# Sixteen chunk buffers, stores on the Pool queue and roots on ScalarE at the end of the last expert

### What is the reference?

```python
x = _layernorm(x + linear_attention(x))            # [8, 2048, 1024]
logits = einsum('bsh,eh->bse', x, Wg)
G, I = top_k(swapaxes(softmax(logits), 1, 2), 512) # each of 8 experts takes 512 tokens
ex = take_along_axis(x, I)
h1 = gelu(einsum('bekh,ehf->bekf', ex, W1) + b1)   # 1024 -> 4096
out = G * (einsum('bekf,efh->bekh', h1, W2) + b2)  # 4096 -> 1024
new_x = zeros.at[I].add(out)
x = _layernorm(x + new_x)                          # (v - mean) / sqrt(var + 1e-5)
```

### What was edited?

Each of the 16 chunks gets a buffer of its own, 14 of them in ring slots of the last expert's pieces 115 to 121, loaded by SyncE as TensorE is done with the piece. Stores are issued by the Pool queue. VectorE does chunks 0 to 3 before it waits for the gathered rows, with the old chain of small operations for the inverse root, four chunks at a time; chunks 4 to 15 get it from ScalarE (Ln, then Exp), each chunk applied after the statistics of the next. `adds(e - 1)` moves ahead of a weight piece's load. `HOLD` is empty.

```diff
+        for gi in range(115, 122):
+            fb += [rsf(gi % RING, 0, 1024), rsf(gi % RING, 1024, 2048)]
...
+            sync.wait_ge(s_add, 64 * 7)
+            for c in range(NCH):
+                if c >= 2 and c % 2 == 0:
+                    k = c // 2 + 2
+                    if k < 8:
+                        sync.wait_ge(s_h, 32 * 7 + 4 * (k + 1))
+                    else:
+                        sync.wait_ge(s_wp, 6 * 7 + k - 7)
+                sync.dma_start(out=fb[c], in_=x1acc[128 * c:128 * (c + 1), :]
+                               ).then_inc(s_fld[c], 16)
...
-                wload(gi)
                 if k == 0 and e > 0:
                     adds(e - 1)
...
+                if gi not in HOLD:
+                    wload(gi)
...
-            for i in range(NFB):
-                gpsimd.wait_ge(s_fst[i], 16 * ((NCH + NFB - 1 - i) // NFB))
+            for c in range(NCH):
+                gpsimd.wait_ge(s_fn, c + 1)
+                gpsimd.dma_start(out=out_d[128 * c:128 * (c + 1), :],
+                                 in_=fb[c]).then_inc(s_fst, 16)
+            gpsimd.wait_ge(s_fst, 16 * NCH)
...
+            def fstat(c):
+                vector.wait_ge(s_fld[c], 16)
+                if c >= 8:
+                    vector.wait_ge(s_fv, c - 7)
+                dv(vector.bn_stats(fst[:, c % 4, 0:6], fb[c][:, 0:512]))
+                dv(vector.bn_stats(fst[:, c % 4, 6:12], fb[c][:, 512:1024]))
+                if c < 4:
+                    dv(vector.bn_aggr(fmv[:, c, :], fst[:, c % 4, :]))
+                else:
+                    vector.bn_aggr(fmv[:, c, :], fst[:, c % 4, :]).then_inc(s_fv, 1)
...
+            def fapply(c):
+                if c < 4:
+                    rs = fy[:, c:c + 1]
+                else:
+                    vector.wait_ge(s_fr, 2 * (c - 4) + 2)
+                    rs = frs[:, c, 1:2]
+                vector.tensor_scalar(fb[c], fb[c], fmv[:, c, 0:1], rs,
+                                     ALU.subtract, ALU.mult).then_inc(s_fn, 1)
...
                 if e == 7:
+                    for c in range(4):
+                        fstat(c)
+                    frsqrt4()
+                    for c in range(4):
+                        fapply(c)
                     vector.wait_ge(s_row, 64)
...
-                    for p in range(6):
-                        fstats(p)
+                    fstat(4)
+                    for c in range(5, 12):
+                        fstat(c)
+                        fapply(c - 1)
+                    fapply(11)
...
                     if e == 7 and hh == 0:
-                        fstats(6)
-                        fstats(7)
+                        fstat(12)
+                        for c in range(13, NCH):
+                            fstat(c)
+                            fapply(c - 1)
+                        fapply(NCH - 1)
...
                 else:
+                    for c in range(4, NCH):
+                        scalar.wait_ge(s_fv, c - 3)
+                        scalar.activation(frs[:, c, 0:1], fmv[:, c, 1:2], AF.Ln,
+                                          bias=EPSC).then_inc(s_fr, 1)
+                        scalar.wait_ge(s_fr, 2 * (c - 4) + 1)
+                        scalar.activation(frs[:, c, 1:2], frs[:, c, 0:1], AF.Exp,
+                                          scale=-0.5).then_inc(s_fr, 1)
```

More of the change, by code:

```diff
@@ L26 @@
 NPC = 16
-NFB = 10
+HOLD = ()
 MAGIC = float(0x5F3759DF)
@@ L139, in build_program @@
         G = sb("G", [128, E, 4], F32)
[L140 to L145, removed]
+        fst = sb("fst", [128, 4, 12], F32)
+        fmv = sb("fmv", [128, NCH, 2], F32)
+        fvt = sb("fvt", [128, 4], F32)
+        fy = sb("fy", [128, 4], F32)
+        ft = sb("ft", [128, 4], F32)
+        fi = sb("fi", [128, 4], I32)
+        frs = sb("frs", [128, NCH, 2], F32)
         rst = sb("rst", [128, 4, 12], F32)
@@ L182, in build_program @@
         fb = [xgf[:, 0:1024], xgf[:, 1024:2048]]
-        for i in (11, 12, 0, 1):
-            fb += [rsf(i, 0, 1024), rsf(i, 1024, 2048)]
-        fb_piece = [None, 115, 116, 117, 118]
+        for gi in range(115, 122):
+            fb += [rsf(gi % RING, 0, 1024), rsf(gi % RING, 1024, 2048)]
         TRIU = cb[:, C_TRIU:C_TRIU + 128]
@@ L223, in build_program @@
         s_row = sem("s_row")
-        s_fld = [sem(f"s_fld{i}") for i in range(NFB)]
-        s_fst = [sem(f"s_fst{i}") for i in range(NFB)]
+        s_fld = [sem(f"s_fld{i}") for i in range(NCH)]
+        s_fst = sem("s_fst")
+        s_fv = sem("s_fv")
+        s_fr = sem("s_fr")
         s_fin = sem("s_fin")
@@ L422, in _ @@
                 e, k = divmod(gi - RING, NPC)
-                wload(gi)
                 if k == 0 and e > 0:
                     adds(e - 1)
+                    if e == 7:
+                        for gh in HOLD:
+                            wload(gh)
+                if gi not in HOLD:
+                    wload(gi)
                 if e == 0 and k == 10:
@@ L1010, in _, with frsqrt4 @@
             picked(1)
[L1012 to L1020, removed]
+            def fstat(c):
[8 more added lines that the diff above has]
+                    vector.bn_aggr(fmv[:, c, :], fst[:, c % 4, :]).then_inc(s_fv, 1)
+            def frsqrt4():
+                dv(vector.tensor_scalar_add(fvt[:].unsqueeze(2), fmv[:, 0:4, 1:2], EPS))
                 dv(vector.tensor_single_scalar(fi[:], fvt[:].bitcast(I32), 1,
```

### Where does the old version spend its time?

The page is one execution under the profiler, slowest core; times in us unless marked ns, Lnnn a source line. Parts: engine busy times, 40 slices in busy tenths (PEclk is TensorE's granted clock), DMA queues, the critical chain, the costliest instruction groups (busy, mean ns, idle before and its releaser), DMA issues.

```text
span 1239.9 us, 14400 instructions; the slowest of 8 cores (1227.1 to 1239.9 us)
## 1 busy us (share of the span) xinstructions
PE 1044.3 (84%) x5250; PEld 528.2 (43%) x5250; DVE 281.5 (23%) x793; ACT 286.7 (23%) x447; POOL 247.2 (20%) x351
## 2 busy tenths in 40 slices
PE   3979903899999999999999999999999999970050
PEld 2768802344444444444444444444444444430020
DVE  2364362641200120011002001200110010045563
ACT  2232201330242034113402420341133024100001
POOL 1311121112151132113211411331132112100001
PEclk8675555999999999999999999999999999995575
DMA  9983279679999999999999999999999999825432
GB/s 274 188 197 127 108 136 180 108 135 163 171 156 181 172 160 163 188 165 162 185 172 171 165 181 170 172 162 180 172 170 163 182 170 164 177 84 178 136 119 102
DMA packets 55800, 201.86 MB, mean 163 GB/s; under 512 B 6564, under 2 KB 7076, under 8 KB 55220
## 3 DMA queue, kind: packets, MB, share of 16 engines
q0 software_dynamic: 44976, 162.16, 77.6%
q1 hardware_dynamic: 10756, 38.80, 9.0%
HBM read 298.05 MB, written 37.75 MB: 271 GB/s over the span
## 4 chain that ended last, share of the span: by engine, by line
PE 74%; DVE 10%; DMA 5%; issue 4%; another core or an unknown queue 3%; ACT 1%; DVEq 1%; POOL 0%; SPq 0%; ACTq 0%; POOLq 0%
PE yA L610 32%; PE yB L652 16%; PE yA L652 8%; PE b L652 8%; PE b L520 4%; DMA ring<-x1acc 2%; DVE cmp L988 1%; PE b L554 1%; DMA outsb<-x1acc,idx 1%; PE b L454 1%; DVE fst L1017 1%; PE yB L514 1%; DMA exg<-x1b,idx 1%; PE yA L514 1%
## 5 line engine op out<-in xcount | busy, mean ns | idle before, releaser
L610 PE MATMUL yA<-exg,ring 128*128 128x512 bf16 x2048 | 450.0, 380 | 1.2 <-DVE exg L970 1.1
L610 PEld LDWEIGHTS yA<-exg,ring 128*128 128x128 bf16 x2048 | 199.4, 98 | 240.6 <-issue 3.2
L652 PE MATMUL yB<-ring,h 128*128 128x512 bf16 x1024 | 233.6, 382 | 73.0 <-DVE outsb L1070 73.0
L1170 ACT ACTIVATE h<-yA,b1f 128x512 bf16<-128x512 f32 x256 | 175.9, 687 | 290.1 <-PE yA L610 289.9
L357 POOL DMA_DIRECT2D ring<-w x128 | 73.0, 570 | 637.9 <-PE yA L610 290.1
L652 PEld LDWEIGHTS yB<-ring,h 128*128 128x128 bf16 x1024 | 100.6, 98 | 195.9 <-issue 77.1
L652 PE MATMUL b<-ring,h 128*128 128x512 bf16 x512 | 115.7, 379 | 0.0
L652 PE MATMUL yA<-ring,h 128*128 128x512 bf16 x512 | 115.2, 379 | 0.0
L1070 DVE SCALAR_TENSOR_TENSOR outsb<-yB,G,gb 128x512 f32<-128x512 f32 x28 | 21.0, 751 | 395.3 <-PE yB L652 381.6
L1190 ACT ACTIVATE gb<-b2bc,G 128x512 f32<-128x512 f32 x56 | 38.7, 716 | 170.2 <-DVE outsb L1070 170.2
L652 PEld LDWEIGHTS b<-ring,h 128*128 128x128 bf16 x512 | 50.1, 98 | 60.4
(11 more groups left out here) (199 smaller groups left out, 614.1 us busy)
## 6 DMA issues: line engine op xcount, KB each, us to landing
ring<-w POOLq DMA_DIRECT2D x256, 512.0 KB, 26.1
x1acc<-ring SPq DMA_DIRECT2D x16, 512.0 KB, 2.9
ring<-x1acc SPq DMA_DIRECT2D x12, 512.0 KB, 5.7
out<-ring SPq DMA_DIRECT2D x12, 512.0 KB, 3.2
h<-x SPq DMA_DIRECT2D x2, 2048.0 KB, 15.0
x1b<-ring SPq DMA_DIRECT2D x16, 256.0 KB, 2.2
outsb<-x SPq DMA_DIRECT2D x1, 2048.0 KB, 25.7
exg<-x SPq DMA_DIRECT2D x1, 2048.0 KB, 31.5
```

Source lines behind the costliest of these rows:

```text
L610: mm = tensor.matmul(o, wt[:, k, 128 * (kk % 4):128 * (kk % 4 + 1)], exT[:, k, :], start=(k == 0), stop=(k == 7))
L652: mm_ = tensor.matmul(bank[s], h1[:, 512 * (8 * q + f) + 128 * s:512 * (8 * q + f) + 128 * (s + 1)], wt[:, f, :], start=(q == 0 and f == 0 ...
L1170: scalar.activation(h1[:, 512 * kk:512 * (kk + 1)], yA[:, 512 * (kk % 2):512 * (kk % 2) + 512], AF.Gelu_apprx_tanh, bias=b1f[:, kk, e:e + ...
```

### How long did it take before?

| what | value |
| --- | --- |
| median of 3 runs (range) | 1247.56 us (1246.74 to 1250.59) |
| profiled execution: time, span of slowest core | 1241.66 us, 1239.9 us |
| PE, DVE, ACT busy over the span | 84%, 23%, 23% |
| PE busy in 1100-1110, 1110-1180, 1180-1190, 1190-1200 us | 9.24, 0, 7.71, 8.91 us |
| DVE busy in 1110-1180 us | 40.3 us |
| mean rate of all DMA queues | 163 GB/s |

### What was predicted before the run?

VectorE bounds the last expert's end: rows 1096, bias to 1101, eight chunks to 1124, evictions to 1131, four chunks to 1143, tail to 1169 against 1239.9, 71 us less. Predicted 1177 us, range 1164 to 1197.

### Faster or slower?

Change in run time: -5.0%.

The changed kernel takes 1188.19 us (median) against 1249.01 us for the kernel before, measured again beside it: a ratio of 0.9504, 95% interval 0.9471 to 0.9537. The forecast was 1177 us in a range of 1164 to 1197. One of its four runs fell into a slower state, in which one die shows a lower clock (1255.88 us); the ratios here compare fast runs alone. The profiled execution took 1189.03 us, with a span of 1187.2 us on its slowest core, core 0; in the profile before, the slowest was core 3.

The account below looks back on a forecast made before the run.

Parts of the forecast that it names:

- VectorE holds TensorE up at the end: End of the last expert: VectorE is the bound, and TensorE waits 73.0 us for its first eviction.
- The load round trip and the root's operations leave VectorE's stretch: Final layernorm: each pair's store, load and landing goes; the root's 5.1 us a pair moves to ScalarE.
- eight chunks were put at 23 us: Final layernorm after the bias: eight chunks at about 2.9 us each with gaps make 23 us, from 1101 to 1124.
- four at 12: Final layernorm after the four evictions: four more chunks take 12 us, from 1131 to 1143.
- the tail at 26: End of the kernel: the tail, 27.2 us before, takes 26 us without its table load, ending at 1169.
- The tail's table load is gone: Tail of the kernel: its table load falls out, so 27.2 us become 26.
- Four early chunks fit into the 84 us: Before the last expert's row gather: four layernorm chunks are done in VectorE's 84 us of idling.
- Rows ready at 1096 us: Last expert: the gathered rows are ready at 1096 us; with 4.9 us of bias, VectorE is at 1101.
- the forecast end of 1169: End of the summed chain on the trace's clock: 1169 us against 1239.9, 71 us less.
- loads and stores would keep up with each other: Final layernorm: 16.8 MB of loads and stores over some 70 us should just keep up; otherwise some gain returns.
- The scatter-adds are issued one weight piece earlier: Scatter-adds, landing late with 44.1 us of waiting: issuing them one weight piece earlier gains at most a few us.
- The rival: Seven experts: earlier adds starve TensorE some 8 us each, contention leaves 50 us of gain; 1254 us; slower: 0.03.

### Why it came out 61 us faster, and what of the forecast missed

The kernel went from 1249.01 to 1188.19 us, ratio 0.9504 (0.9471 to 0.9537). The main cause is VectorE's work between the bias of the last expert's rows and the end of the program: 143.6 us before, 67.0 after, as means over eight cores, while the bias itself starts 16 us later than before. That is -76.6 + 16.2 = -60.4 us in the mean of the cores, against -60.8 in the medians.

Where the 76.6 us lay was shown by putting parts of the change back. With the small operations of the roots back on VectorE the stretch was 103.2 us: 36.2 us are the roots, a table load of 1.3 us in ScalarE's tail among them. With also the stores back between the loads on SyncE it was 115.9: 12.7 us are waits for loads (15.5 with that edit alone). The remaining 27.7 us up to the kernel before are the size of two of its pairs of chunks, 13.96 us each, which the change does ahead of the stretch; in the changed kernel, where a chunk costs less, moving these four chunks back behind the bias cost 15.9 us. That these 27.7 us are the early chunks alone is argued from the size and not shown by a run of its own, and whether the number of buffers has a part was not tried.

The steps of the forecast, one by one:

- VectorE holds TensorE up at the end: right. TensorE's wait for the first eviction fell from 73.0 to 23.0 us: on the slowest cores VectorE came to it 36 us sooner (1145.3 against 1181.4 us), and TensorE ended its first half some 14 us later.
- The load round trip and the root's operations leave VectorE's stretch: right, each shown by a run that put it back. The gain behind the bias was put a little low: eight chunks were put at 23 us and took 20.0, four at 12 and took 9.9, the tail at 26 and took 25.0. A chunk costs 2.4 to 2.5 us, not 2.9, as the gaps between its operations are smaller. The tail's table load is gone, as forecast: the changed kernel's ScalarE loads the table once, at its first Ln after 57.4 us of idling, while VectorE is at the statistics of the next chunk. The page "ScalarE: Activation LUTs" of the Trainium skill, section "Table sets: the hidden batching unit", says that Ln and Exp lie in one set and need one load. The trace agrees: this is the only table load in the groups by line of ScalarE, 1060 to 1187 us:

```profile
L1209 ACT ACT_TABLE_LOAD x1 | 1.3, 1283 | 57.4 <-DVE fmv L1016 57.4
```

- Four early chunks fit into the 84 us in which VectorE idles before the gathered rows: right for the changed kernel, but partly by luck. The early chunks read the same `x1acc`, so their loads too wait for the scatter-adds; on the slowest core the first could start only after 74.9 us of the idling, and the four ended at 1114.3 us, 5.9 us before the rows were there. They cost nothing because the gather was late. With twelve loads held until the gather had landed they ended 1.6 to 3.2 us after it on all eight cores, and it was they that set the start of the bias.

- Rows ready at 1096 us, that is, with the gather as it was: this step failed. The slowest core started its bias at 1120.25 us, 24.2 us later than forecast: 20.0 us are its last gather (34.52 us in place of 14.57), 3.0 us the later issue of that gather on this core (1085.57 against 1082.52), and 1.2 us the start of 1097.25 us in the kernel before, which the forecast took as 1096. The terms behind it, shorter than forecast, hid a part: less 3 us of the eight chunks, 2 of the four and 1 of the tail, 18.2 us are left, which is the difference between the forecast end of 1169 and the span of 1187.2 us. In the medians the miss is 11.2 us (1188.19 against 1177), as the profiled execution of the kernel before ran some 7 us below its median. The forecast asked only whether loads and stores would keep up with each other, and not what sixteen loads do to a gather that is issued at the same moment; the first ten go out within 7 us on every core, the others over some 20 us after. The slowest of the four gathers took 35.0 us in the mean of the cores, in place of 16.9. Five windows show the crowding: two of the kernel before first, 1080 to 1100 us, then three of the changed kernel, 1090 to 1120 us (window: length, busy us of PE, PEld, DVE, ACT and POOL, granted clock, DMA share, GB/s):

```profile
1080.00:1090.00 10.00, 10.00 (x48) 4.51 (x47) 0.00 (x0) 0.00 (x0) 2.85 (x3) 1.00 0.89 339
1090.00:1100.00 10.00, 10.00 (x48) 4.51 (x46) 2.75 (x3) 0.00 (x0) 0.00 (x0) 1.00 0.06 24
```

```profile
1090.00:1100.00 10.00, 6.59 (x30) 2.83 (x29) 3.08 (x6) 0.00 (x0) 0.00 (x0) 1.00 1.00 297
1100.00:1110.00 10.00, 3.76 (x9) 1.31 (x10) 4.86 (x21) 0.00 (x0) 0.00 (x0) 0.60 0.99 301
1110.00:1120.00 10.00, 9.95 (x42) 4.33 (x42) 3.78 (x9) 0.00 (x0) 2.73 (x4) 0.89 1.01 305
```

Before, the DMA engines were nearly idle (0.06) from 1090 us on, while the last gather landed at 1097.1 us. After, they are full for 30 us, with loads, the gather, the last weight piece and the first stores among them. Holding loads 4 to 15 until the gather had landed cut the gather to 25.5 us and gave 0.9435 of the time before, against 0.9504; the intervals just overlap. The page "DMA: Bandwidth & Descriptors" of the Trainium skill, section "Issuing engines are not separate DMA queues", says that transfers from the sync and gpsimd queues run on the same 16 engines and interleave; the trace agrees, since the gather on one queue took 34.0 to 35.2 us in the means of three kernels that issue all sixteen loads on the other, and 25.5 us with twelve of them held.

The other part of the delay is the order in the Pool queue. With the scatter-adds put back behind the weight piece, and all sixteen loads still issued freely, the gather landed after 24.5 us. The traces show how the two parts add, on the cores where they have the landing of the last weight transfer, which stands ahead of the gather in the Pool queue. With the adds moved ahead of a piece, three pieces stand between them and the gather, two before:

| kernel | gather issued to last weights landed, us | from there to last gather landed, us |
| --- | --- | --- |
| before (three loads), 3 cores | 16.0 to 16.9 | 5.2 to 5.8 |
| adds behind the piece again, sixteen loads, 4 cores | 14.1 to 17.7 | 10.2 to 14.3 |
| adds ahead, twelve loads held, 4 cores | 22.6 to 25.6 | 5.0 to 5.7 |
| changed (adds ahead, sixteen loads), 4 cores | 24.4 to 27.4 | 12.2 to 14.8 |

In the means the order is some 9 us (25.9 against 16.5) and the loads some 8 us (13.6 against 5.5), together 17.5 of the 18 us. The two middle rows come from other chips; two more kernels with the adds ahead and sixteen loads, on the chip of the held loads, have means of 25.0 and 25.9, and of 13.0 and 13.8 us. The changed kernel with both put back was not run.

- The scatter-adds are issued one weight piece earlier, which the forecast gave at most a few us: no gain was seen, and its price was overlooked. The gather was issued 1.8 us earlier than before in the mean, but behind one weight piece more, which is the 9 us above. With the order put back the time was 0.9461 of the time before, against 0.9504, with intervals that overlap; so the earlier place brought nothing that can be seen, and whether it cost some us stays open.

- The rival, that the adds starve TensorE in each of seven experts and the time ends at 1254 us: did not come about. A load of weights held TensorE up once, for 9.6 us at the last piece on the slowest core, and TensorE then still waited 23.0 us for VectorE.

### What carries over to other kernels?

Where one engine works through chunks in order, read one round of its chain in time: the length from one apply to the next, 13.96 us here, showed two removable costs, small operations and a load issued behind a store. Putting them back for six pairs cost 36.2 us (5.1 us a pair, as the trace of the kernel before has it, would be 30.6) and 12.7 to 15.5 us. When transfers are taken off a chain so that all can start at once, look at what else is issued at that moment and what stands ahead of it in its queue: here sixteen loads, and one weight piece more ahead of it, made the gather that the chain needed first twice as long, and gave back 18 of 77 us. Let the transfer that is needed first go first; then ask what is the next to end last, here the early chunks.

### What did the runs show of the hardware?

The slowest of the four gathers of the last 512 rows took 14.1 to 18.9 us with three loads issued beside it and two weight pieces behind the scatter-adds, 22.6 to 25.5 us with sixteen loads and two pieces, 21.9 to 29.1 us with four loads and three pieces, and 32.4 to 38.1 us with sixteen and three. The loads were on another queue, the pieces on the gather's own. In the last case, on the slowest core, the DMA engines were busy for 0.99 to 1.01 of each window from 1090 to 1120 us, at 297 to 305 GB/s.

On the slowest core TensorE stood still from 1096 to 1106 us for a weight piece whose last transfer had been issued at 1035 us and landed 70.8 us later; the granted clock, 1.00 (2.4 GHz) up to 1100 us, averaged 0.60 in the window after it and 0.89 in the next, between its two levels (1.2 and 2.4 GHz). It cost nothing here, as TensorE then waited 23.0 us for VectorE.
